# A graph network's edge counting and attention sums: the sums of W times a taken from TensorE to VectorE, self loops added later, and one signal for four marks

### What does this kernel compute?

```python
def gat_conv(x, src, dst, W, a_src, a_dst, b):          # N, E, D, H, C = 1250, 40000, 768, 4, 192
    h = (x @ W).reshape(N, H, C)
    as_n = (h * a_src).sum(-1)
    ad_n = (h * a_dst).sum(-1)
    e = jax.nn.leaky_relu(as_n[src] + ad_n[dst], NEG_SLOPE)
    m = jax.ops.segment_max(e, dst, num_segments=N)
    p = jnp.exp(e - m[dst])
    s = jax.ops.segment_sum(p, dst, num_segments=N)
    alpha = p / (s[dst] + 1e-16)
    return jax.ops.segment_sum(alpha[:, :, None] * h[src], dst, num_segments=N).reshape(N, H * C) + b
loops = jnp.arange(N)
src, dst = jnp.concatenate([edge_index[0], loops]), jnp.concatenate([edge_index[1], loops])   # dst sorted before
x1 = jax.nn.relu(x @ W_ah + b_ah)                        # x: layer norm of the input
xs = [jax.nn.relu(gat_conv(x1, src, dst, W, a_s, a_d, b)) for each of three layers]
node_emb = jnp.concatenate(xs, axis=1)
return jax.nn.relu(node_emb @ W_out + b_out)             # then a residual and a mixture-of-experts FFN
```

### What does the change do?

The sums of W times a are made by DVE in the second stretch: a is loaded into all 128 partitions, and each chunk takes eight multiply-reduces of 192 elements, two for each head. The transposes, the small matmuls and ACT's evictions of them are gone, and so is the marking of self loops in each bucket: PE opens a bucket with a product of zeros instead, and `turn_counts` adds an identity to the diagonal blocks. The key-side mark compares 16-bit keys, laid with the four of a group side by side, so that PE reads its weights with a step of four elements; GpSimd writes these keys from the unchanged ones. The four column marks of a group give one signal, and PE waits once for the group.

```diff
-        two_buckets = sb("two_buckets", [P, 1], F32)
-        key_t = sb("key_t", [P, 2, GT, NG], F32)
+        key_t = sb("key_t", [P, NG, GT], F32)
+        near_t = sb("near_t", [P, 2, NG, GT], F16)
         col_t = sb("col_t", [P, GT, NG], F32)
-        cells = sb("cells", [P, BD * SQ], F16)
+        cells_q = sb("cells_q", [P, BD * SQ, GT], F16)
-        a1h = sb("a1h", [P, 2 * GT, BD * SQ], BF16)
+        a1h = sb("a1h", [P, 2, BD * SQ, GT], BF16)
         b1h = sb("b1h", [P, 2 * GT, SW + 1], BF16)
-        sa1h = sb("sa1h", [BD, 2, BD * SQ], BF16)
-        sb1h = sb("sb1h", [BD, 2, SW + 1], BF16)
+        nothing = sb("nothing", [1, SW], BF16)
...
+        a_bc = sb("enc_a_bc", [128, 2, D], F32)
+        prod = sb("enc_prod", [128, 2, D], F32)
+        wa = sb("enc_wa", [128, KD, L, 2 * H], F32)
-        wa_sums = acc[:, 1, 256:256 + CHUNKS * 2 * H]
+        score_sb = prod.rearrange("p a d -> p (a d)")[0:SCORES, 0:N]
...
                         sp.wait_ge(w_lo_made, KD - RING + m + 1)
                     else:
-                        sp.wait_ge(w_turned, m - RING + 1)
+                        sp.wait_ge(w_summed, m - RING + 1)
                     sp.dma_start(w[:, slot, :], wg_dram[m // KD, m % KD * 128:(m % KD + 1) * 128, :]).then_inc(w_in[slot], 16)
...
+                def load_a(l):
+
+                    if l:
+                        sp.wait_ge(w_summed, l * KD)
+                    for k, a in enumerate((a_src_dram, a_dst_dram)):
+                        sp.dma_start(a_bc[:, k, :], a[l:l + 1, :].broadcast_to([128, D])).then_inc(a_in, 16)
+
                 for m in range(RING):
                     load_chunk(m)
+                load_a(0)
...
-                    if b2 < LN_PAIRS:
-                        for m in ((4 * b2 - 2, 4 * b2 - 1, 4 * b2), (4 * b2 + 1,))[k]:
-                            if 0 <= m and m + RING < CHUNKS:
-                                load_chunk(m + RING)
-                            elif m >= 0:
-                                load_first(m + RING - CHUNKS)
+                    m = i - 2 * LN_PAIRS
+                    if 0 <= m < CHUNKS:
+                        if m % KD == KD - 1 and m < CHUNKS - 1:
+                            load_a(m // KD + 1)
+                        if m + RING < CHUNKS:
+                            load_chunk(m + RING)
+                        else:
+                            load_first(m + RING - CHUNKS)
...
                 with pool.Fori(0, NB // 2) as b2:
                     for k in range(2):
-                        keys = key_t[:, k, :, :]
                         pool.wait_ge(bucket_done, b2 * 2 + (k + 1))
-                        pool.tensor_tensor(keys, keys, two_buckets[:, :].unsqueeze(2).broadcast_to([P, GT, NG]), ALU.subtract
+                        pool.tensor_tensor(near_t[:, k, :, :], key_t[:, :, :],
+                                           base[:, bass.ds(b2 * 2 + (k + 2), 1)].unsqueeze(2).broadcast_to([P, NG, GT]), ALU.subtract
                                            ).then_inc(keys_moved, 1)
 
             @block.tensor
...
                     for q in range(GT):
                         last = pe.transpose(ps_t[:, h, q * NG:(q + 1) * NG], rows[:, q, :], ident[0:NG, 0:NG])
                 last.then_inc(keys_turned, 1)
-                pe.wait_ge(a_rows_in, 32)
-                pe.transpose(acc[:, 1, 400:400 + 2 * CHUNKS], a_rows[:, :], ident[0:2 * CHUNKS, 0:2 * CHUNKS]).then_inc(a_turned, 1)
                 pe.wait_ge(ranges_in, 16)
                 pe.sem_inc(onehot_used, 2)
-                pe.sem_inc(self_used, 2)
                 pe.sem_inc(ln["lo_made"], 2)
                 pe.sem_inc(r_made, 2)
+                pe.wait_ge(nothing_made, 1)
                 done = pe.alloc_register("granules_done")
                 pe.reg_mov(done, 0)
 
                 def bucket(b2, k, span):
 
-                    pe.wait_ge(self_ready, b2 * 2 + (k + 1))
                     pe.wait_ge(bucket_copied, b2 * 2 + (k + 1))
-                    pe.matmul(ps_c[:, k, 0:SW], sa1h[:, k, :], sb1h[:, k, 0:SW], start=True, stop=True,
-                              skip_group_check=True).then_inc(self_used, 1)
+                    pe.matmul(ps_c[:, k, 0:SW], nothing[:, 0:BD * SQ], nothing[:, :], start=True, stop=True, skip_group_check=True)
                     lo, hi = span
                     with pe.Fori(lo, hi) as g:
                         n = pe.snap(done, min_val=0, max_val=NG * NB)
+                        pe.wait_ge(onehot_ready, n + 1)
                         for q in range(GT):
                             at = bass.ds((n % 2) * GT + q, 1)
-                            pe.wait_ge(onehot_ready, n * GT + (q + 1))
-                            last = pe.matmul(ps_c[:, k, 0:SW], a1h[:, at, :].rearrange("p o c -> p (o c)"),
+                            last = pe.matmul(ps_c[:, k, 0:SW], a1h[:, bass.ds(n % 2, 1), :, q].rearrange("p o c -> p (o c)"),
                                              b1h[:, at, 0:SW].rearrange("p o c -> p (o c)"), start=False, stop=True,
                                              skip_group_check=True)
                         last.then_inc(onehot_used, 1)
...
                                              stop=(c == KD - 1 and w_part is w_lo))
                     last.then_inc(acc_full, 1)
 
-                def turn_chunk(m):
-
-                    slot, count = ring_slot(KD + m)
-                    pe.wait_ge(w_in[slot], count)
-                    if m:
-                        sum_chunk(m - 1)
-                    else:
-                        pe.wait_ge(a_placed, 1)
-                    for c in range(KD):
-                        last = pe.transpose(acc[:, c // 4, c % 4 * 128:(c % 4 + 1) * 128], w[:, slot, c * 128:(c + 1) * 128], ident[:, :])
-                    last.then_inc(w_turned, 1)
-
-                def sum_chunk(m):
-
-                    pe.wait_ge(wt_made, m + 1)
-                    heads = a_heads.rearrange("p (s l) f -> p s l f", s=2)[:, :, m // KD, :]
-                    for c in range(KD):
-                        last = pe.matmul(wa_sums[:, m * 2 * H:(m + 1) * 2 * H], wt[:, m % 2, c, :], heads[:, :, c * H:(c + 1) * H],
-                                         start=(c == 0), stop=(c == KD - 1), skip_group_check=True)
-                    last.then_inc(wa_summed, 1)
-
                 def seek_scores(nb):
 
+                    pe.wait_ge(wa_made, 1)
                     pe.wait_ge(x1_lo_made, NBLK * KD + 2)
                     for c in range(KD):
                         for x_part, a_part in ((x1_hi, wa_hi), (x1_hi, wa_lo), (x1_lo, wa_hi)):
...
                                             ident[0:SCORES, 0:SCORES])
                     last.then_inc(scores_turned, 1)
 
-                for b2 in range(LN_PAIRS):
+                with pe.Fori(0, LN_PAIRS) as b2:
                     spans = load_spans(pe, b2)
                     for k in range(2):
-                        if b2:
-                            turn_chunk(4 * b2 - 2 + k)
                         ln["turn_tile"](pe, b2, k, ident)
                     for k in range(2):
                         bucket(b2, k, spans[k])
-                        turn_chunk(4 * b2 + k)
-                sum_chunk(CHUNKS - 1)
-                pe.wait_ge(wa_made, 1)
                 pe.wait_ge(padded, 2)
                 pe.wait_ge(w_lo_made, KD)
                 pe.wait_ge(ln["lo_made"], NT + 2)
...
                 for c in range(RING):
                     act.dma_start(w[:, c, :], w_dram[c * 128:(c + 1) * 128, :]).then_inc(w_in[c], 16)
                 act.dma_start(bias[:, :], b_dram.rearrange("(c p) -> p c", p=128), allow_slow_non_contiguous=True).then_inc(bias_in, 16)
-                for k, a in enumerate((a_src_dram, a_dst_dram)):
-                    act.dma_start(a_rows[k * CHUNKS:(k + 1) * CHUNKS, :], a.rearrange("l (c p) -> (l c) p", p=128)).then_inc(a_rows_in, 16)
                 act.sem_inc(bucket_copied, 2)
                 act.sem_inc(stored[0], 16)
                 act.sem_inc(stored[1], 16)
...
                 for c in range(KD):
                     act.wait_ge(w_in[c % RING], 16 * (c // RING + 1))
                     act.activation(w_hi[:, c, :], w[:, c % RING, :], ACT.Copy).then_inc(w_hi_made, 1)
-                act.wait_ge(a_turned, 1)
-                act.wait_ge(a_cleared, 1)
-                columns = acc[:, 1, 400:400 + 2 * CHUNKS].rearrange("p (s c) -> p s c", c=KD)
-                for rows_at, cells_at, at in ((slice(0, 128), slice(0, 15, 14), slice(0, 4, 3)),
-                                              (slice(0, 128), slice(9, 24, 14), slice(2, 6, 3)),
-                                              (slice(0, 64), slice(4, 19, 14), slice(1, 5, 3)),
-                                              (slice(64, 128), slice(5, 20, 14), slice(1, 5, 3))):
-                    last = act.activation(a_heads[rows_at, :, cells_at], columns[rows_at, :, at], ACT.Copy)
-                last.then_inc(a_placed, 1)
```

(102 more changed lines are left out.)

### What did one profiled run look like?

One profiled execution on the slowest core, in us unless ns is written; L12 is line 12 of the kernel. 1 busy time (PEld: TensorE's weight loads), 2 busy tenths in 40 slices (PEclk: granted clock), 3 DMA queues, 4 the chain that ended last, 5 costly groups with the idle time before them and its releaser, 6 DMA issues. The chain is left out here.

```text
span 1778.7 us, 24379 instructions
## 1 busy us (share of the span) xinstructions
PE 1421.0 (80%) x7577; PEld 1270.7 (71%) x7578; DVE 1126.6 (63%) x2217; ACT 485.6 (27%) x877; POOL 196.3 (11%) x299
## 2 busy tenths in 40 slices
PE   2888888866699975999999994799995227778875
PEld 1456666524699975999999994799993116677765
DVE  7655478673599956999899891523324679254542
ACT  2011111112122123555545542422212200233421
POOL 2000011110000000000000001200000400344443
PEclk9966699865899997999999997799995655899997
DMA  6012100016544329562122214731104302254442
GB/s 174 25 43 77 56 23 25 28 47 166 158 154 130 101 82 218 137 159 79 50 72 79 64 31 131 221 82 53 53 1 141 107 0 78 83 188 154 158 142 70
DMA packets 81629, 170.75 MB, mean 96 GB/s; under 512 B 16134, under 2 KB 45094, under 8 KB 80038
## 3 DMA queue, kind: packets, MB, share of 16 engines
q1 hardware_dynamic: 56792, 113.79, 22.0%
q10 hardware_dynamic: 18746, 32.72, 6.6%
q0 software_dynamic: 6000, 23.05, 3.9%
HBM read 125.98 MB, written 49.99 MB: 99 GB/s over the span
## 5 line engine op out<-in xcount | busy, mean ns | idle before, releaser
L1140 PE MATMUL at_acc<-at_h,at_q 125*125 125x193 f32 x2400 | 396.6, 329 | 29.4 <-DVE at_q L1096 18.0
L1140 PEld LDWEIGHTS at_acc<-at_h,at_q 125*125 125x125 f32 x2400 | 395.7, 189 | 30.3 <-issue 18.3
L1047 ACT ACTIVATE at_e<-at_e,src_score 125x1250 f32<-125x1250 f32 x120 | 160.6, 1338 | 183.1 <-DVE at_e L1084 182.9
L1084 DVE SCALAR_TENSOR_TENSOR at_e<-at_d_bc,src_score 125x1250 f32<-125x1250 f32 x120 | 181.7, 1516 | 28.1 <-DMA at_d_bc<-dd_dram 28.1
L1096 DVE SCALAR_TENSOR_TENSOR at_q<-at_e,at_cntt 125x1250 f32<-125x1250 f32 x120 | 174.6, 1456 | 6.5 <-DMA at_cntt<-cntt_dram 5.9
L912 DVE CUSTOM_DVE_ANT_0 pj_junk<-as_bc,far 125x1250 bf16<-125x1250 f32 x120 | 166.9, 1457 | 14.4 <-PEq L723 14.4
L404 PE MATMUL ps_c<-b1h,a1h 125*128 x476 | 130.9, 361 | 38.6 <-DVE b1h L649 30.2
L644 DVE TENSOR_TENSOR a1h<-cells,key_t 125x512 f16 x119 | 83.1, 698 | 88.1 <-PE ps_c L404 82.6
L404 PEld LDWEIGHTS ps_c<-b1h,a1h 125*128 x476 | 47.4, 105 | 119.8 <-issue 107.9
L649 DVE TENSOR_SCALAR b1h<-cols,col_t 125x313 f16 x476 | 115.0, 304 | 0.0
L1303 PE MATMUL mx_acc<-mx_w_hi,mx_emb_hi 128*125 128x384 f32 x360 | 94.5, 344 | 2.2 <-DVE mx_y L1259 1.1
(11 more groups left out here) (308 smaller groups left out, 2514.5 us busy)
## 6 DMA issues: line engine op xcount, KB each, us to landing
ex_w<-in_w_dram SPq DMA_DIRECT2D x16, 1152.0 KB, 6.6
at_d_bc<-dd_dram SPq DMA_DIRECT2D x12, 1093.8 KB
h_dram<-pj_ht ACTq DMA_DIRECT2D x30, 337.8 KB
agg_dram<-at_agg SPq DMA_DIRECT2D x12, 840.0 KB
mx_a_in<-agg_dram ACTq DMA_DIRECT2D x30, 336.0 KB
enc_w<-in_W_dram SPq DMA_DIRECT2D x24, 384.0 KB, 3.1
mx_w<-in_W_out_dram SPq DMA_DIRECT2D x18, 384.0 KB, 3.8
at_h<-h_dram ACTq DMA_DIRECT2D x2, 3377.5 KB
```

The source lines that it names most:

```text
L1047: act.activation(e[:, T % EB, :], e[:, T % EB, :], ACT.Exp, bias=src_score2[:, l, i, h:h + 1]).then_inc(e_made, 1)
L1084: dve.scalar_tensor_tensor(out=e[:, T % EB, :], in0=d_bc[:, n % 2, 0, :], scalar=src_score[:, l, i, h:h + 1], in1=d_bc[:, n % 2, 1, :], op ...
L1140: last = pe.matmul(acc[:, bank(n, b), o * CH:(o + 1) * CH], q[:, T % QB, j * P:(j + 1) * P], h_sb[:, (l * NT + i) * H + h, :], start=(i == ...
```

### How fast was the old version?

| | |
|---|---|
| Time, median of 3 runs | 1776.21 us (1774.38 to 1780.17) |
| Profiled execution: its own time, its span | 1780.47 us, 1778.7 us |
| Busy: PE, DVE, ACT, POOL | 1421.0, 1126.6, 485.6, 196.3 us |
| L404, PE matmuls of the marks, 476 | 130.9 us, 361 ns each |
| L644, DVE key-side mark of a group, 119 | 83.1 us, 698 ns each; 88.1 us idle before, 82.6 of it for PE |
| L649, DVE column mark, 476 | 115.0 us, 304 ns each |
| Granted TensorE clock, mean | 0.864 of full speed |

### What was expected?

PE's attention sums were taken to bound the first stretch, and DVE the second after the change. 1776 - 79 (first stretch) + 8 (second) - 8 (third) gave about 1697 us, between 1672 and 1728 us.

### Did it help?

Faster: a run takes 3.3% less time than it did.

The kernel after took 1718.8 us (median of 4 runs, 1717.8 to 1719.1) and the kernel before 1777.28 us beside it (4 runs, 1774.38 to 1780.17): a ratio of 0.967, 95% interval 0.9653 to 0.9687, 58.5 us saved. The profiled spans are 1717.1 us after and 1778.7 us before, with a mean granted clock of 0.854.

A forecast was written before the change was run, and what follows sets the result against it.

The forecast's parts named there:

- forecast gain of 79 us: Whole kernel: 1776 us to about 1697 us; the first stretch alone was also to save 79 us.
- the sums left PE: First stretch: PE sets the pace; 45.5 us of 8-column matmuls and 27.2 us of transposes go, leaving PE about 72 us.
- the first stretch was to need 92 us: First quarter, 10 buckets, 171 us before: PE and DVE, 72 to 74 us each, hand over group by group; 79 us saved.
- the 15 us: First stretch, DVE: key-side mark with 16-bit operands falls from 702 to about 400 ns, so 15 us less work.
- The second stretch was to grow by 8 us: Second stretch, 132 us before: DVE becomes the limit with 130 us of work plus waits; PE's clock may fall below 0.91.
- 54 us of sums on DVE: Second stretch: 18 chunks of 8 multiply-reduces of 192 elements, near 3 us a chunk, partly overlapped.
- The rival of the prediction: Second stretch: 54 us wholly on top, 324 long matmuls at lower clock 30 us more; about 1781 us; slower 0.02.
- The third stretch was to gain 8 us: Last stretch, 73 us, both engines near 51: 22 cheaper key-side marks and 12 buckets without self marks save about 8 us.
- The diagonal, put at under 2 us: Identity added to the diagonal blocks in place of self marks: claimed to cost under 2 us.

### Why was the prediction right, and too high in its gain?

The prediction was 1697 us, between 1672 and 1728 us, and faster with a chance of 0.96; the kernel took 1718.8 us, 58.5 us less than before. The direction and the main mechanism held. The forecast gain of 79 us was 21 us too large.

**The main cause: the sums left PE, which set the pace of the first stretch.** The prediction said that PE's 45.5 us of 8-column matmuls and 27.2 us of transposes stood in the way of the buckets, and that DVE waited 68.8 us for PE. With those sums left out of the kernel before, ACT's evictions of them with them, and all marks and waits as they were, it took 1714.91 us beside 1777.99, and the first stretch 109 us in place of 171. So 63 us hung on the sums on PE. In the kernel after, with the sums on DVE in the second stretch, leaving them out saves 10 us (1708.84 us against 1718.8). The trade is 63 us for 10, and the cheaper marks, the zeros and the single wait add the rest: two kernels without sums, one with the old marks and one with all of the new, stand 6 us apart (1714.91 and 1708.84 us). That is 63 - 10 + 6, or 59 us.

**The step that failed: the first stretch was to need 92 us and needed 102.** The prediction took DVE's work, lowered it by 15 us for the 16-bit mark, and added some 18 us for hand-overs. The mark did get cheaper (434 ns in place of 702). Of the 10 us too few, about 5 are busy time of DVE, 78.7 us in place of 74, and about 5 are idle time, 23.3 us of the 102 in place of 18. The wrong step is the 15 us: with the keys put back to 32 bits the mark took 722 ns and DVE's busy time in the stretch rose by 14 us, to 92.3, but the stretch grew by 3 us only, since DVE's idle time before the mark fell from 23.2 to 12.7 us. So the 15 us of the faster mark were counted as time, and all but 3 us turned into idle time of DVE. The mark is faster for its operands: the Trainium skill, in "VectorE: DVE Perf Modes", section "Mode 2×_1P — pack two bf16 into one 32-bit read", asks for a 16-bit type and a step of 1 for two results in a cycle. The trace agrees with it in direction: 512 elements took 722 ns with a 32-bit key and 434 ns with a 16-bit one.

**What set the pace of a group in its place: DVE's own queue.** In the turns in which DVE waited for nothing that the profile shows, a group came a median of 1.70 us after the last one, with a mark of 434 ns and with one of 722 ns. It is not PE's work: with one of the four matmuls of a group left the stretch fell to 95 us only, DVE's waits for PE from 11.1 to 4.6 us, and the distance stayed 1.70 us. It goes with the number of DVE's instructions: with one of four column marks left groups came 1.24 us apart and the stretch fell to 77 us, though PE's matmuls were faster in that run too (360 ns in place of 429). DVE's queue does register work for each mark (shortest, median and longest ns, first and last start; the kernel after):

```profile
L575 DVEq COMPARE_BRANCH  x119: 50/56/80, 36.5 to 351.7; - x119
L578 DVEq FUSED_REGOPS  x173: 53/144/161, 35.0 to 350.1; - x173
L582 DVEq FUSED_REGOPS  x476: 87/93/104, 35.3 to 351.3; - x159
L582 DVEq ALU_OP  x357: 40/40/47, 35.6 to 351.4; - x179
L585 DVEq FUSED_REGOPS  x119: 105/173/191, 36.2 to 351.5; - x119
```

By the medians, 56 + 144 + 4 x 93 + 3 x 40 + 173 make 0.87 us of a group, beside 1.3 us of marks; the rest of the 1.70 us is in shorter records and between the records. The traces show the queue keeping one timetable whatever the mark takes. Two turns of the kernel after, then two of the one with 32-bit keys, each with the queue's branch, its last register instruction and the mark:

```profile
L575 DVEq COMPARE_BRANCH  x2: 56/56/56, 53.0 to 54.7; - x2
L578 DVEq ALU_OP  x2: 47/47/47, 53.5 to 55.2; - x2
L578 DVE TENSOR_TENSOR a1h<-cells_q,near_t x2: 425/425/425, 53.6 to 55.3; 125x512 f16 x2
...
L575 DVEq COMPARE_BRANCH  x2: 56/56/56, 53.2 to 54.9; - x2
L578 DVEq ALU_OP  x2: 47/47/47, 53.7 to 55.4; - x2
L578 DVE TENSOR_TENSOR a1h<-cells_q,near_t x2: 693/694/694, 53.7 to 55.4; 125x512 f16 x2
```

Unrounded, the branch starts 1.13 us after a mark starts, the last register instruction 1.61 us and the next mark 1.70 us after it, in both kernels within 0.01 us. In every turn of the first stretch without a wait the mark starts 44 to 47 ns after that last register instruction ends. So in these turns the mark waits for the queue's work on the loop and its addresses, and a shorter mark only waits longer. No run took the register work away and left the marks. The Trainium skill, in "Advanced Engine Details and Errata", section "Sequencer Loop", says that control instructions are executed by the sequencer while other engine instructions can be read and queued. The trace agrees in so far as the register work for the column marks runs beside the key-side mark.

**The second stretch was to grow by 8 us and grew by 12.** The prediction put 54 us of sums on DVE and made it the limit. The price measured by leaving them out is 10 us of time and 12 us of the stretch; DVE needs about 42 us for them, and some 30 fit beside the other work. The granted clock there went from 0.91 to 0.88, and PE's busy time in the 324 long matmuls from 73.9 to 76.8 us. The rival of the prediction, 54 us wholly on top and 30 us for a lower clock, did not come about.

**The third stretch was to gain 8 us and gained 2 to 3.** DVE's busy time fell from 50.6 to 39.1 us, but DVE also waits there: six of its instructions wait for ACT's copy of the weights, 16.2 us before and 16.9 us after. With 32-bit keys its busy time was 7 us longer and the stretch 3 us. Here as in the first stretch, work taken off an engine that waits was booked as time; what else holds this stretch was not tested. The diagonal, put at under 2 us, cost nothing that shows: from the last bucket to the next stage it is 47 us in place of 49.

**The single wait** is worth 7 us: with a signal and a wait for each mark the kernel took 1725.81 us. The 16-bit keys are worth 12 us (1730.59 us without them), 5 of them in the second stretch, where DVE also has the sums. These two make 19 us where the sums are DVE's, while all new marks made 6 us where no engine had the sums. In the first stretch the two reckonings agree, 8 us each; they part in the second, where the two kernels without sums gain nothing from the new marks (130 us with the old, 132 with the new) and the two changes are worth 6 us with the sums on DVE. So a cheaper mark pays in the second stretch only once DVE is full there.

### What carries over to other kernels?

When small matmuls and transposes stand in program order between the pieces of a loop on the engine that sets the pace, price them by leaving them out: here 73 us of busy time were worth 63 us, and the same sums cost 10 us on an engine that had idle time beside the long matmuls. A shorter instruction in a loop of short instructions with register addresses gave little by itself here, 3 us of 14; look at the distance from one turn of the loop to the next, and if the idle time grows as the instruction shrinks, take instructions out of the loop. Subtract the saved busy time only where that engine has no idle time in the stretch.

### What did the runs show of the hardware?

- A loop of five DVE instructions with addresses from registers turned every 1.70 us (median of the turns without a wait), with 1.3 us of work in it and with 1.5 us. Each first instruction started 44 to 47 ns after the queue's last register instruction had ended.
- Multiply-reduces of 128x192 32-bit elements with an accumulator read took 351 ns each (median), and followed one another every 0.28 us.
- PE read its weights with a step of four 16-bit elements; a weight load took 113 ns in place of 99 (medians), and eight matmuls at the higher clock took 1.27 us, against 1.26 us before.
- The granted clock can read too high: from 37 to 77 us it read 1.00 in one trace and 0.58 in another, and the same matmuls took 461 and 459 ns (medians). At a granted clock of 1.00 from 77 to 87 us, with one column mark for each group, they took 297 ns. So compare the length of the same matmul before two mean clocks.
